# Linear attention and routed experts: another order of the stages, and key-value products of 129 columns

**Trace summary.** The page is one execution under the profiler, slowest core; times in us unless marked ns, Lnnn a source line. Parts: engine busy times, 40 slices in busy tenths (PEclk is TensorE's granted clock), DMA queues, the critical chain, the costliest instruction groups (busy, mean ns, idle before and its releaser), DMA issues.

```text
span 159.3 us, 4683 instructions
## 1 busy us (share of the span) xinstructions
PE 142.7 (90%) x1138; PEld 134.4 (84%) x1138; DVE 111.3 (70%) x399; ACT 100.3 (63%) x321; POOL 120.4 (76%) x141
## 2 busy tenths in 40 slices
PE   3977699799979999999999999999999999999810
PEld 3966599698967888899899999999999999999710
DVE  3899986999977888899356655655677755655420
ACT  7434897999355667665666666666667666555500
POOL 7755420799778888888886857878878888888774
PEclk9999999999999999999999999999999999999995
DMA  4999100599918987668739997779788988633211
GB/s 147 320 330 418 45 4 0 189 345 280 266 32 253 312 250 209 188 169 210 178 100 235 263 313 197 190 176 212 193 189 173 178 177 173 105 37 37 49 49 49
DMA packets 26986, 28.83 MB, mean 181 GB/s; under 512 B 3025, under 2 KB 20945, under 8 KB 26833
## 3 DMA queue, kind: packets, MB, share of 16 engines
q1 hardware_dynamic: 21808, 23.69, 48.1%
q0 software_dynamic: 4864, 4.79, 20.1%
q10 hardware_dynamic: 288, 0.07, 0.2%
HBM read 17.92 MB, written 10.62 MB: 179 GB/s over the span
## 4 chain that ended last, share of the span: by engine, by line
PE 78%; DVE 9%; POOL 3%; ACT 3%; DMA 3%; issue 2%; DVEq 1%; SPq 1%
PE bank L678 23%; PE bank L666 22%; PE bank L615 6%; PE bank L631 5%; PE bank L648 4%; PE bank L621 4%; PE bank L639 3%; POOL out L398 3%; DVE stats L725 3%; PE bank L574 3%; PE bank L562 3%; DMA x<-in_x 3%; PE bank L658 2%; DVE xn L773 2%; PE bank L605 1%
## 5 line engine op out<-in xcount | busy, mean ns | idle before, releaser
L513 ACT ACTIVATE hT<-bank,b 128x128 f32<-128x128 f32 x156 | 44.5, 368 | 26.5 <-PE bank L666 26.3
L390 POOL DMA_INDIRECT out<-rows,token_at x24 | 37.9, 1580 | 8.0 <-DVE rows L1000 4.4
L678 PE MATMUL bank<-w,hT 128*128 x312 | 42.8, 280 | 0.7 <-ACT hT L513 0.7
L666 PE MATMUL bank<-zT,feat_k 128*128 128x128 f32 x312 | 41.2, 275 | 0.0
L678 PEld LDWEIGHTS bank<-w,hT 128*128 128x128 f32 x312 | 37.8, 191 | 2.2 <-issue 1.5
L666 PEld LDWEIGHTS bank<-zT,feat_k 128*128 128x128 f32 x312 | 37.9, 192 | 0.0
L377 POOL DMA_INDIRECT rows<-z_rows,token_at x24 | 24.2, 1010 | 4.4 <-issue 4.4
L406 POOL TENSOR_TENSOR feat_k<-feat_k,k_exp 128x256 f32<-128x256 f32 x16 | 14.4, 920 | 9.8 <-ACT k_exp L492 9.2
L985 DVE TENSOR_SCALAR zT<-xn,ln_g,ln_b 128x128 f32 x39 | 14.3, 367 | 8.9 <-issue 8.1
L1000 DVE SCALAR_TENSOR_TENSOR rows<-y_own,weight,rows 128x128 f32 x39 | 13.9, 357 | 8.3 <-DVE y_own L992 6.7
L385 POOL TENSOR_SCALAR scaled<-rows 128x128 f32<-128x128 f32 x24 | 15.0, 627 | 2.4 <-DMA rows<-z_rows,token_at 1.6
(11 more groups left out here) (122 smaller groups left out, 255.9 us busy)
## 6 DMA issues: line engine op xcount, KB each, us to landing
feat_k<-in_w1T SPq DMA_DIRECT2D x39, 256.0 KB, 4.0
z_rows<-xn SPq DMA_DIRECT2D x4, 528.0 KB, 4.9
z_base_rows<-xn SPq DMA_DIRECT2D x8, 264.0 KB, 5.3
x<-in_x SPq DMA_DIRECT2D x8, 256.0 KB, 4.6
w<-in_w2T SPq DMA_DIRECT2D x1, 2048.0 KB, 10.3
out<-x SPq DMA_DIRECT2D x8, 256.0 KB
z_base_rows<-x SPq DMA_DIRECT2D x16, 128.0 KB
b<-in_b SPq DMA_DIRECT2D x1, 512.0 KB, 5.1
```

The costliest lines, as they stand in the source:

```text
L390: g.indirect_dma_start(out=out_rows, out_offset=bass.IndirectOffsetOnAxis(ap=token_at[:, t:t + 1], axis=0), in_=rows[:, t, 0:D], in_offset ...
L513: last = a.activation(hT[:, par, c * P:(c + 1) * P], bank[hidden_bank(s)][:, c * P:(c + 1) * P], ACT.Relu, bias=b1[:, c, bass.ds(e, 1)])
L666: last = t_.matmul(bank[hidden_bank(s)][:, c * P:(c + 1) * P], w1_now[:, s % W1_RING * FC + c, :], zT[:, s % ZT_RING, :], start=True, stop ...
L678: last = t_.matmul(bank[y_bank(s)][:, 0:D], hT[:, par, c * P:(c + 1) * P], w2[:, bass.ds(e * (FC * D) + c * D, D)], start=(c == 0), stop=( ...
```

**Starting point.**

- median of 3 runs: 161.09 us (160.94 to 161.15)
- profiled execution: 161.04 us, span 159.3 us
- busy PE: 142.7 us (90%)
- busy DVE, ACT, POOL: 111.3, 100.3, 120.4 us
- DMA: 28.83 MB, 181 GB/s over the span

**Computes.**

```python
xn = layernorm(x)
q, k, v = elu(xn @ Wq.T) + 1, elu(xn @ Wk.T) + 1, xn @ Wv.T
kv = einsum('bnhd,bnhm->bhdm', k, v)
den = einsum('bnhd,bhd->bnh', q, k.sum(axis=1))
att = (einsum('bnhd,bhdm->bnhm', q, kv) / (den + 1e-6)) @ Wo.T
aff = xn @ centroids.T
e, alpha = argmax(aff), sigmoid(max(aff))
h = relu((layernorm(xn) * g[e] + b[e]) @ w1[e].T + b1[e])
out = x + att + xn + alpha * (h @ w2[e].T + b2[e])
```

**Patch.**

- Values: ScalarE copies 13 of the 16 batches, VectorE batches 11, 13 and 15 (`V_BY_DVE`, a `copy_v` of its own). The table load of Exp stands behind all copies; the Sqrt instructions of the last chunk stand behind the copy of batch 2. Waits on a copy go to one of two semaphores (`values_of`, `values_up_to`). VectorE chooses in two parts of 16 tiles.
- Statistics: no filler after the first step of the first chunk.
- Key-value products: `v_all` has one column of ones, not 16, so a product has 129 columns (`KVS`). `mask_kv` becomes two instructions: one spreads the column of sums over 16 head columns and masks it, one masks the state.
- Keys 14 and 15 are projected before the tokens product, which comes after batch 9; queries 0 and 1 before batches 12 to 15. Numerator 0 waits for the first mask alone. The features of queries 0 and 1 stand before the last two masks on VectorE.
- In the loop over j the query product of batch j + 1 follows the numerator of j - 1, the output product comes ahead of `second`, and ScalarE adds the small constant to the denominators (`denominators`). The words are loaded into registers at j = 10, and `owners` runs at s = 1.
- GpSimd: 20 tiles are added and 12 written whole (24 and 8 before), 27 gathers stand before the first scatter (26 before), and 20 scalings are GpSimd's; VectorE scales and adds the base for 12 tiles instead of 8.

```diff
@@ -24,6 +24,7 @@
+    KVS = D + 1
@@ -31,13 +32,15 @@
-    FILLED = 9
+    FILLED = 8
...
-    CHOOSE = (0, 16, 28, 32)
+    CHOOSE = (0, 16, 32)
+    V_BY_DVE = (11, 13, 15)
+    WORDS_AT = 10
@@ -45,7 +48,8 @@
-    TOKENS_AT = 10
+    TOKENS_AT = 9
+    VALUES_FIRST = 12
@@ -53,7 +57,8 @@
-    EARLY = 24
+    EARLY = 20
+    UNSCATTERED = 27
@@ -206,6 +211,20 @@
+        def values_up_to(eng, b):
...
+            by_dve = [n <= b for n in V_BY_DVE].count(True)
+            wait_for(eng, v_copied, b + 1 - by_dve)
+            wait_for(eng, v_by_dve, by_dve)
...
+        def values_of(eng, b):
...
+            by_dve = [n <= b for n in V_BY_DVE].count(True)
+            if b in V_BY_DVE:
+                eng.wait_ge(v_by_dve, by_dve)
+            else:
+                eng.wait_ge(v_copied, b + 1 - by_dve)
@@ -357,7 +376,7 @@
             for j in range(PER_WORD):
...
-            g.memset(v_all[:, :, E + D:E + KVW], 1.0).then_inc(aug_ready, 1)
+            g.memset(v_all[:, :, E + D:E + KVS], 1.0).then_inc(aug_ready, 1)
@@ -407,12 +426,12 @@
-            for t in range(EARLY + SCALE_LAG):
+            for t in range(UNSCATTERED):
...
-                if t >= SCALE_LAG:
+                if SCALE_LAG <= t < EARLY + SCALE_LAG:
@@ -420,8 +439,8 @@
-                if EARLY + SCALE_LAG + t < NT:
-                    gather(EARLY + SCALE_LAG + t)
+                if UNSCATTERED + t < NT:
+                    gather(UNSCATTERED + t)
@@ -471,15 +490,14 @@
             for gr in range(2, NG + LAG):
...
-                if gr == 2:
-                    sqrt_of(2)
-                    sqrt_of_second()
-                    a.activation(warm[:, :], mean[:, 0:1], ACT.Exp, scale=0.0)
                 for j in range(TG // TB):
-                    copy_v((gr - LAG) * TG // TB + j)
...
-            act.wait_ge(max_ready, len(CHOOSE) - 1)
-            a.activation(alpha_e[:, :], aff_max[:, :], ACT.Exp, scale=-1.0).then_inc(sig_exp, 1)
+                    b = (gr - LAG) * TG // TB + j
+                    if b not in V_BY_DVE:
+                        copy_v(b)
+                    if b == 2:
+                        sqrt_of(2)
+                        sqrt_of_second()
+            a.activation(warm[:, :], mean[:, 0:1], ACT.Exp, scale=0.0)
@@ -491,7 +509,10 @@
-            for b in range(NB):
+            exp_of_k(0)
+            act.wait_ge(max_ready, len(CHOOSE) - 1)
+            a.activation(alpha_e[:, :], aff_max[:, :], ACT.Exp, scale=-1.0).then_inc(sig_exp, 1)
+            for b in range(1, NB):
@@ -502,6 +523,13 @@
+            def denominators(b):
...
+                act.wait_ge(num_done, b + 1)
+                wait_for(act, rden_ready, b)
+                nd = num_bank(b)[:, 0:TB * KVW].rearrange("p (j c) -> p j c", j=TB)
+                a.activation(den[:, :, :], nd[:, :, D:KVW], ACT.Copy, bias=EPS_ATT).then_inc(den_ready, 1)
@@ -524,13 +552,18 @@
-            steps.word(0)
-            for j in range(FFN_AT + NSTEP):
+            exp_of_q(0, 0)
+            exp_of_q(1, 1)
+            for j in range(1, FFN_AT + NSTEP):
...
-                if j < NB:
-                    exp_of_q(j, j % 2)
...
+                if j - 1 < NB:
+                    denominators(j - 1)
+                if j + 1 < NB:
+                    exp_of_q(j + 1, (j + 1) % 2)
+                if j == WORDS_AT:
+                    steps.word(0)
@@ -556,7 +589,8 @@
             def values(b):
...
-                wait_for(pe, v_copied, b - V_BANKS + 1)
+                if b >= V_BANKS:
+                    values_of(pe, b - V_BANKS)
@@ -567,8 +601,8 @@
-                if b == K_EARLY:
-                    pe.wait_ge(v_copied, NB - 1)
+                if K_EARLY <= b < K_BANKS:
+                    values_of(pe, NB - 2 if b == 2 else NB - 3)
@@ -609,23 +643,29 @@
             def keys_values(b):
...
+                if b == 0:
+                    values_up_to(pe, NB - 1)
...
-                at = b % KV_PER_BANK * KVW
+                at = b % KV_PER_BANK * KVS
                 for j in range(TB):
-                    last = t_.matmul(bank[KV[b // KV_PER_BANK]][:, at:at + KVW], feat_k[:, TB * b + j, :], v_all[:, TB * b + j, E:E + KVW],
+                    last = t_.matmul(bank[KV[b // KV_PER_BANK]][:, at:at + KVS], feat_k[:, TB * b + j, :], v_all[:, TB * b + j, E:E + KVS],
...
             def project_q(b):
+                if b <= 2:
+                    pe.wait_ge(k_exp_ready, (NB - K_BANKS + 1, NB - K_BANKS + 2, NB)[b])
...
             def num(b, par):
...
-                pe.wait_ge(kv_ready, NB)
...
+                    pe.wait_ge(kv_ready, KV_PER_BANK)
...
+                else:
+                    pe.wait_ge(kv_ready, NB)
@@ -683,35 +723,40 @@
             for b in range(K_EARLY, K_EARLY + K_BANKS):
...
-            for b in range(NB - 1):
-                if K_EARLY + K_BANKS <= b + K_BANKS < NB:
+            for b in range(TOKENS_AT + 1):
+                if b >= K_EARLY:
...
-                if b == TOKENS_AT:
-                    tokens()
-            pe.wait_ge(k_exp_ready, NB)
+            for b in range(TOKENS_AT + 1 + K_BANKS, NB):
+                project_k(b)
+            tokens()
+            for b in range(TOKENS_AT + 1, VALUES_FIRST):
+                keys_values(b)
...
-            keys_values(NB - 1)
+            project_q(1)
+            for b in range(VALUES_FIRST, NB):
+                keys_values(b)
...
+            pe.wait_ge(w2_in, 16)
...
-            steps.word(0)
-            pe.wait_ge(w2_in, 16)
             for j in range(1, FFN_AT + NSTEP + 1):
...
-                if j < NB:
-                    project_q(j)
...
+                if j + 1 < NB:
+                    project_q(j + 1)
...
+                if 0 <= j - 3 < NB:
+                    out_project(j - 3, (j - 3) % 2)
+                if j == WORDS_AT:
+                    steps.word(0)
...
-                if 0 <= j - 3 < NB:
-                    out_project(j - 3, (j - 3) % 2)
@@ -744,7 +789,7 @@
-                step(v_.tensor_tensor(ms_a[:, 2, 0:n], st[:, :, 2], st[:, :, 5], ALU.add), filling)
+                step(v_.tensor_tensor(ms_a[:, 2, 0:n], st[:, :, 2], st[:, :, 5], ALU.add), until_there)
@@ -789,16 +834,16 @@
-            moments(0, seen)
+            moments(0, seen, nothing)
...
-            moments(1, seen)
+            moments(1, seen, seen)
...
-            moments(2, rows_1)
+            moments(2, rows_1, rows_1)
@@ -833,7 +878,7 @@
-                dve.wait_ge(v_copied, CHOOSE[c + 1] // TB)
+                values_up_to(dve, CHOOSE[c + 1] // TB - 1)
@@ -908,13 +953,21 @@
+            def copy_v(b):
...
+                dve.wait_ge(v_done, b + 1)
+                v_.tensor_copy(v_all[:, TB * b:TB * (b + 1), 0:E + D],
+                               v_bank(b)[:, 0:TB * (E + D)].rearrange("p (j d) -> p j d", j=TB)).then_inc(v_by_dve, 1)
...
+            copy_v(V_BY_DVE[0])
...
-            for c in range(1, len(CHOOSE) - 2):
+            for b in V_BY_DVE[1:]:
+                copy_v(b)
+            for c in range(1, len(CHOOSE) - 1):
...
-            choose(len(CHOOSE) - 2)
@@ -924,8 +977,11 @@
-                v_.tensor_tensor(kv_all[:, some, :], bank[KV[g]][:, 0:n * KVW].rearrange("p (b c) -> p b c", c=KVW),
-                                 head_mask[:, :].unsqueeze(1).to_broadcast([P, n, KVW]), ALU.mult).then_inc(kv_ready, n)
+                state = bank[KV[g]][:, 0:n * KVS].rearrange("p (b c) -> p b c", c=KVS)
+                v_.tensor_tensor(kv_all[:, some, D:KVW], state[:, :, D:KVS].to_broadcast([P, n, H]),
+                                 head_mask[:, D:KVW].unsqueeze(1).to_broadcast([P, n, H]), ALU.mult)
+                v_.tensor_tensor(kv_all[:, some, 0:D], state[:, :, 0:D],
+                                 head_mask[:, 0:D].unsqueeze(1).to_broadcast([P, n, D]), ALU.mult).then_inc(kv_ready, n)
@@ -934,13 +990,10 @@
+            mask_kv(2)
...
-            mask_kv(2)
...
-            owners()
...
-            mask_kv(4)
-            mask_kv(5)
@@ -959,13 +1012,12 @@
-            def divide(b, par, between):
+            def divide(b, par):
...
-                v_.tensor_scalar(den[:, :, :], nd[:, :, D:KVW], EPS_ATT, None, ALU.add).then_inc(den_ready, 1)
-                between()
...
+                wait_for(dve, heads_ready, b)
@@ -1000,29 +1052,24 @@
-            def nothing_between():
-                pass
...
-            def attention(j):
...
-                q = (lambda: features_q(j, j % 2)) if j < NB else nothing_between
-                if 0 <= j - 1 < NB:
-                    divide(j - 1, (j - 1) % 2, q)
-                else:
-                    q()
...
+            features_q(0, 0)
+            features_q(1, 1)
+            mask_kv(4)
+            mask_kv(5)
...
-            dve.wait_ge(own_ready, 2)
+            dve.wait_ge(expert_ready, 1)
...
-            steps.word(0)
-            for j in range(FFN_AT + NSTEP + 2):
+            for j in range(1, FFN_AT + NSTEP + 2):
...
-                attention(j)
```

(9 more changed lines are left out.)

8 lines of the change are left out of this document (4 added, 4 removed).

**Outcome.** Faster: a run takes 3.6% less time than it did.

The changed kernel takes 155.28 us, the median of four runs (154.98 to 155.86), against 161.08 before in the same session: a ratio of 0.964, with a 95% interval of 0.961 to 0.967. Forecast were 155.1 us and a range of 153.9 to 158.0. Run again in a later session it gave 154.77 (153.61 to 155.84), ratio 0.965 [0.960, 0.969].

The account below looks back on a forecast made before the run. TensorE, then GpSimd's queue, bound the kernel (161.04 us); with the first scatter at 92.6 plus 58.8 of queue, the last scatter ends at 151.4 instead of 157.46, 6.0 sooner: 155.1 us, range 153.9 to 158.0.

Parts of the forecast that it names:

- Values stage: VectorE's normalising, value copies and expert choices: the last choice ends at 26.75 instead of 28.22, 1.45 us sooner.
- That it gives nothing: Rival, chance 0.15: in the values stage, copies and the later choice eat the 1.45 us; time 156.6.
- VectorE's chain from choice to first mask keeps its length: Key-value stage: apart from 0.1 us for the extra mask instruction, no change, so the first mask is done at 37.1.
- The dense stretch: TensorE from key-value batch 9 to the end of the key-value products: 7.1 us without waits, ending at 44.2.
- Numerator 1 3.8 sooner: Turn into attention: numerator 1 waits for the last mask and starts at 45.25 instead of 49.04.
- Attention … the change leaves its amount as it is: Attention and the 39 expert steps: TensorE's own work, its amount unchanged; the expert stage shifts by 3.7 us.
- Owners at step 1: Four VectorE instructions, 1.9 us in all, moved to expert step 1, where VectorE idles 1.58; without cover, 0.3 us.
- Base table: Its last piece's issue starts at 76.75, its last transfer is issued at 77.65, and it lands at 82.4.
- the rival of an early landing: Rival, chance 0.11: the base table lands early, GpSimd catches up and TensorE's floor decides; time 154.3.
- GpSimd stalls some 4 us: GpSimd's queue: gather 20 comes up at 78.35 and waits for the base table, taken to land at 82.4.
- The rule on ports: VectorE's two-port instructions lock out GpSimd's descriptor writes; 0.1 us forecast; rival, chance 0.03: 0.28 for each of four scalings, 156.2.
- 129 columns: Key-value products: the narrower product is worth 0.05 us for each of seven batches on the dense stretch, 0.3 in all.

Follow-up runs that it names:

- The first run above: The changed kernel with the old split of tiles (24 added, 8 written whole, 26 gathers first): 157.78 us, ratio 0.986 to the kernel before.
- the two comparisons: The changed kernel with products of 144 columns and one mask instruction again, run in two sessions: 155.58 us (ratio 0.970) and 155.38 us (ratio 0.968).

**Why the prediction was right, and which of its steps were not.**

**The forecast and its mechanism held:** TensorE and then GpSimd's queue, the queue ending last, the first scatter near 92.6 (92.20), no gaps behind it, the end near 151.4 (151.82), and VectorE's last row near 149.5 (149.21). The first run above shows that the queue would have set the end without the new split. But several terms were off, and they cancelled: the last piece of the base table was issued 0.3 late and landed 0.9 sooner than taken, the seven gathers behind took 0.2 more (10.43 from gather 20 to the first scatter, for 10.2), and the queue from there to its end 0.8 more (59.62 for 58.8). That gives 151.8 for 151.4. That the forecast lies within 0.2 us of the median is luck, the more so as 151.4 and 3.58 make 155.0 and not the 155.1 written; single executions of the changed kernel lie between 153.6 and 155.9.

- *Values stage: right.* The choice ended at 26.84 (26.75), and there is no wait of 1.12. Inside, two terms cancelled: a copy takes 0.43 in its row, and the three moved the chain by 1.40 (1.05 taken), while the two choices took 1.68 and 1.77 (1.85 taken for each). That it gives nothing is refuted by the run with the table load back, which lost 3.0 us; of the 2.55 by which its numerator 0 was late, 1.3 fell in the stretch with the lower clock.
- *"VectorE's chain from choice to first mask keeps its length": wrong by 0.7.* From the choice's last instruction to the end of the mask it took 10.41 before (28.03 to 38.44) and 11.14 after. A wider last instruction and the cast of the token numbers now ahead of the weights are 0.32, other instructions 0.34, and the second mask instruction 0.07 (0.1 taken). Of the 0.34 the rows give the kind: before, two small instructions took 0.71 and 0.73 where 0.18 is usual, and the wide one that makes `tile_hot` 0.69; now that one takes 1.21, and two others 0.69 and 0.59. I had moved the chain sooner without asking what ran beside it at the new time.
- *The dense stretch:* 7.21 from batch 9 to numerator 0, 7.1 predicted. Right, but started 0.7 late.
- *"Numerator 1 3.8 sooner": 2.9,* from the 0.7 of batch 9, and 0.1 each in the dense stretch and between the two numerators.
- *"Attention … the change leaves its amount as it is": wrong in my favour.* Numerators stood 1.81 and 1.68 apart by turns before; now they stand 1.59 apart up to 58.81 and 1.69 or 1.70 behind 62.65: 1.07 were gained between numerator 1 and the first expert product (24.64 and 23.57), against a load of the words that cost about 0.6, one of the gaps between numerators being 1.91 and the next 1.93, where I had 0.1. Together with the point before, the expert stage shifted by 4.0 and not 3.7.
- *Owners at step 1:* hidden, as said; the first expert product to the last row took 79.50, and 79.53 before.
- *Base table:* the three transfers of the last piece started from 77.02 on (76.75 predicted), the last of them at 77.95 (77.65), and gather 20 began 3.8 after that, where I took 4.7 from the nearest rows. Too late by 0.3 and too short by 0.9: 81.77 for 82.4. In the other runs where gather 20 waited for the table it began 3.7 to 5.1 after the start of the last transfer. So the 2.3 us that the prediction worked out for the rival of an early landing are seen in none. The Trainium skill, DMA: Bandwidth & Descriptors, "Anatomy of one DMA", gives that fit for transfers that GpSimd issues, and this piece is SyncE's. The spread of 1.4 us compares with 2.3 between this kernel's own times (153.6 to 155.9); whether it is the cause wasn't tested.
- *"GpSimd stalls some 4 us": 0.66.* Not because the table came sooner, but because the queue came later, at 81.28 and not 78.35: gather 0 at 43.35 instead of 42.5, one gather of 1.34 instead of 1.01 (at 73.52), and three scalings that waited 0.56, 0.62 and 0.63 for gathered rows between 55 and 60 us. Before, that part of the queue had no such wait. It cost nothing, since the table would have held it anyway; so the length of that wait, which I had named as a sign, could not tell right from wrong; the start of gather 20 could. Gather 0 itself was late for another reason than the prediction has: it let the indexes come "with the tokens product at 42.2", while its own sum for TensorE ends that product at 40.7. The indexes were ready at 42.44, behind VectorE's words, and the gather began 0.91 after that, where I took 0.3.
- *The rule on ports:* the 20 adding scatters took 1.602 on average, against 1.580 for the 24 before: 0.4 us in all (0.1 or so forecast), where four scalings of 0.28 would be 1.1. The small instructions of 0.18 us took 0.6 to 0.8 beside GpSimd's sums, and ended with them. The Trainium skill, SBUF — State Buffer, "Who interferes with whom", says that a VectorE instruction in a two-port mode, or with two inputs in SBUF beside a GpSimd read, and one of GpSimd shut each other out for a whole instruction. The trace agrees with it for the sums; for the scatters it shows at most a third of it.
- *129 columns:* 0.3 taken; some 0.6 to 0.9 by the two comparisons, one of them over two sessions and the other not clear of zero, and nothing in the stages. Open.

What stays open besides: why the chain differs by 0.34 in detail, since no run separated each instruction, and why the landing of the last piece varies by over 1 us.

**What to carry to other kernels.**

Two edits that each move another bound are worth more together than apart (here 5.8 us for 2.3 and 1.1), so before dropping one that gives little alone, ask whether the other bound hid it. When a chain moves in time, go through what runs beside it at the new place. And work is a filler for a wait only if its own operands are there: a scaling moved ahead of a waiting gather waited for the rows of a gather just issued, and the filler cost 1%.

**What the runs showed that was not expected.**

- After 2.60 us of idle time TensorE's granted clock stood at 0.50 for 3 us; after 1.20 at the same place it stayed at 1.00. Putting a table load of 1.28 us back, which made the first mask 1.2 us later, so cost 3.0.
- A VectorE instruction of 128x32 elements took 0.17 to 0.18 us alone and 0.59 to 0.78 when it met one of GpSimd's sums of 0.71 to 0.75 us; the first weight instruction got its 0.18 back when the sums waited, and two others lost theirs.
- GpSimd's first gather began 0.91 us after the end of the instruction that made its indexes whenever it had to wait for them (43.35 and 42.44 in the changed kernel, and 0.9 in every kernel with the changed stages), and 0.17 after its last sum in the kernel before, where the indexes were there. The cause wasn't tested.
